# A state-space scan in tiles of 1024 steps instead of 512, with its C rows spread by DMA and its sums kept in PSUM

## The chip, the cores and the metric

One core of one Trainium2 chip runs the whole program. The metric is the device time of one execution in microseconds, the median of several runs. The engines named are TensorE (PE; its weight loads PEld), VectorE (DVE), ScalarE (ACT), GpSimd (POOL) and SyncE (SP), which issues DMAs. TensorE's clock is granted at one of two levels, 2.4 GHz (1.0 in the profile) or 1.2 GHz (0.5).

## The reference, cut to what matters

Eight images of 64 x 64 positions and 96 channels go through a convolution block with a selective scan, a linear attention without softmax and a feed-forward block with rounded numbers. The scan takes nearly all the time. L is 4096 steps, in four directions (rows, columns, and both backwards), D_INNER 192 channels, 16 states each:

```python
def step(h, inp):
    ul, dl, Bl, Cl = inp
    dA = jnp.exp(dl[..., None] * A)
    h = dA * h + (dl * ul)[..., None] * Bl[:, :, None, :]
    y = jnp.einsum('bkdn,bkn->bkd', h, Cl)
    return (h, y)
...
y = ys.transpose(1, 2, 3, 0)
return y + xs * Dk[None, :, :, None]
```

B, C and the rank-6 input of delta are projections of the convolved image; delta is a softplus. The results of the four directions are added at their positions, normalized, gated and projected back.

## The kernel before

**Units.** Channels are spread over partitions. Channels 0 to 127 of one state make a unit of 128 partitions: 16 units (half 0). The other 64 channels of two states share a unit: 8 units (half 1). So a tile of T = 512 steps has U = 24 units, a direction k has 8 tiles, an image 32 tiles and 768 units. Directions 1 and 3 run over columns, so a tile of the image or of y is strided there (`tile_of`, L286); in directions 2 and 3 the scan runs backwards. Tiles of one direction hand the state over; the first tile of a direction starts from 0.

**The stations of a unit u.**
- TensorE spreads the unit's row of B over the partitions: `spread_b` (L466 to 473), one bf16 matmul with a selecting matrix, into one of three PSUM banks, once the scan of unit u-3 is done. The C rows are spread the same way, two units at a time (`spread_c`, L475 to 484).
- ScalarE makes the decay exp(delta*A) (`decay`, L753) into a ring of three, and copies the C rows out of PSUM (`copy_c`, L760).
- VectorE multiplies the B row by delta*x in place in PSUM (`mult`, L1016) and scans (`scan`, L1029): h = da*h + x. Its order is mult u+1, scan u.
- POOL multiplies h with the C row (`product`, L1251), in SBUF.
- TensorE adds the products into the PSUM bank of y with a float32 identity (L495; a float32 matmul shows as two), for half 1 with a folding matrix (L497). Two more banks hold y, one the projections.
- After the last unit of a half, VectorE adds the bank to y in SBUF (`take_y`, L1049; L1043 in direction 0, together with the skip term).

**The next tile's inputs** are made between the units of the tile that runs. In each engine's program the places are written out by hand with the unit number v: TensorE projects at v 4 (`project`, L440 and L442), and delta's projection at 11 and 17 (`project_dt`, L453 and L454); ScalarE copies the projection and rounds it (L713, L718), copies the middle part (L722, L723), makes the softplus (L730, L732); POOL takes the rest (L1223) and multiplies delta by x (L1233); VectorE finishes the low part (`low`, L987, v 10) and delta (`finish_delta`, L996, v 14 and 20). delta, delta*x and the stack of B and C rows have two buffers.

**Around the scan.** Each engine has its own queue and works it in order; all waiting is by counting semaphores. After the scan of an image come its normalization, attention and feed-forward block, and with them, the convolution of the next image. At the end of that, the first projection of the next image is made inside the feed-forward loop (L645). SP loads and stores whole images only. `walk` (L311) runs the inner six tiles of a direction as a loop of three rounds.

## Time and profile before

| what | us |
|---|---|
| median of 3 runs | 14155.22 |
| lowest and highest | 14153.67, 14197.05 |
| span of the profiled execution | 14194.3 |
| busy VectorE, TensorE | 13140.7, 12121.3 |
| busy ScalarE, GpSimd | 9032.2, 8995.4 |
| scans with a starting value, 5376 of them | 6820.0 |
| mults, 6144 | 4147.3 |
| POOL's products, 6144 | 7924.9 |

The profiled execution takes 14194.3 us, 39.1 more than the median of the runs. Read it so: busy times say which engine is nearly full; the groups give durations of one; the timeline shows the distance from start to start, which is less than a printed duration where an instruction begins under the tail of the one before. Stretches of the timeline are named in microseconds from the start of the span.

### The profile page before, as it was taken

The page shows a single profiled execution, that of the slowest core. Times are in us where ns is not written, and L with a number is a line of the kernel's source. Part 1 is how long each engine was busy: PE and PEld are TensorE (multiplying, and loading weights), DVE is VectorE, ACT ScalarE, POOL GpSimd, SP SyncE. Part 2 cuts the span into 40 slices and gives each one's busy share as a digit, 9 for nine tenths or more (in the row PEclk, how much of TensorE's full clock was granted, in tenths as well). Part 3 has the DMA queues.
Part 4 walks back from the last instruction along what each step waited for, and adds up shares of the span by engine and source line. Part 5 has one row for each costly group of instructions (what it writes and reads, how often), then busy time and mean ns, then how long its engine had stood idle before and what let it go on. Part 6 is the DMA issues. An engine that isn't in the chain of part 4 may idle for free.

```text
span 14194.3 us, 167779 instructions
## 1 busy us (share of the span) xinstructions
PE 12121.3 (85%) x33072; PEld 4032.2 (28%) x33072; DVE 13140.7 (93%) x15420; ACT 9032.2 (64%) x12707; POOL 8995.4 (63%) x7108
## 2 busy tenths in 40 slices
PE   7888888888888898888888888888898888888887
PEld 2222332223322233222332223222233222322223
DVE  7999889997999978999799997999969999799997
ACT  5666566665666646666566665666646666566664
POOL 4777457774577735777457773677735777367773
PEclk9999999999999979999999999999979999899998
DMA  0000000000000000000000000000000000000000
GB/s 15 1 0 0 9 5 1 0 0 9 5 0 0 0 9 5 1 0 0 9 5 0 0 0 9 5 0 0 1 9 5 0 0 0 9 5 1 0 0 9
DMA packets 7779, 49.00 MB, mean 3 GB/s; under 512 B 2908, under 2 KB 3452, under 8 KB 3862
## 3 DMA queue, kind: packets, MB, share of 16 engines
q1 hardware_dynamic: 7030, 41.33, 0.8%
q14 instruction: 562, 4.60, 0.1%
q8 instruction: 187, 3.06, 0.1%
HBM read 28.74 MB, written 12.58 MB: 3 GB/s over the span
## 4 chain that ended last, share of the span: by engine, by line
issue 46%; POOL 33%; PE 13%; DVE 5%; POOLq 2%; ACT 1%; DVEq 0%; SPq 0%; DMA 0%; ACTq 0%
POOL cp L1251 29%; POOL both L1233 3%; PE ps L420 3%; DVE ps L1016 1%; DVE h L1029 1%; PE ps L572 1%; PE ps L571 1%; PE ps L556 1%; POOL dt L1223 1%; DVE ps L977 1%; PE ps L612 1%; PE ps L415 1%; POOLq L1249 1%; PE ps L545 1%; PE ps L546 1%
## 5 line engine op out<-in xcount | busy, mean ns | idle before, releaser
L1251 POOL TENSOR_TENSOR cp<-h,cp 128x512 f32<-128x512 f32 x6144 | 7924.9, 1293 | 3160.7 <-DVE h L1029 3126.7
L1029 DVE TENSOR_TENSOR_SCAN h<-da,h,ps 128x512 f32<-128x512 f32 x5376 | 6820.0, 1269 | 6.9
L753 ACT ACTIVATE da<-both,a_neg 128x512 f32<-128x512 f32 x6144 | 4423.8, 721 | 3433.3 <-DVE h L1029 3144.1
L1016 DVE TENSOR_TENSOR ps<-both,ps 128x512 f32<-128x512 f32 x6144 | 4147.3, 675 | 173.1 <-PE ps L472 135.3
L495 PE MATMUL ps<-cp,ident 128*128 128x512 f32 x8192 | 4227.6, 597 | 0.0
L472 PE MATMUL ps<-stack,sel_b 96*128 96x512 bf16 x6144 | 2410.7, 393 | 1798.1 <-DVE h L1029 1679.6
L760 ACT COPY cp<-ps 128x1024 f32<-128x1024 f32 x3072 | 3050.0, 993 | 63.1 <-PE ps L482 63.1
L497 PE MATMUL ps<-cp,fold 128*64 128x512 f32 x4096 | 2218.2, 624 | 16.2 <-POOL cp L1251 15.1
L472 PEld LDWEIGHTS ps<-stack,sel_b 96*128 96x128 bf16 x6144 | 590.1, 96 | 5663.0 <-DVE h L1029 5545.7
L482 PE MATMUL ps<-stack,sel_c 96*128 96x512 bf16 x6144 | 1870.3, 386 | 10.4 <-ACT cp L760 10.3
L495 PEld LDWEIGHTS ps<-cp,ident 128*128 128x128 f32 x8192 | 1591.3, 196 | 175.8 <-issue 15.8
L1276 POOL CAST y<-y 128x512 fp8e5<-128x512 f16 x192 | 116.9, 647 | 1740.0 <-DVE y L1189 1735.9
L482 PEld LDWEIGHTS ps<-stack,sel_c 96*128 96x128 bf16 x6144 | 518.4, 98 | 2043.2 <-issue 2022.7
L1029 DVE TENSOR_TENSOR_SCAN h<-da,ps 128x512 f32<-128x512 f32 x768 | 927.5, 1208 | 1.0
L977 DVE SCALAR_TENSOR_TENSOR ps<-cp,taps,ps 128x504 f32<-128x504 f32 (+2 forms) x640 | 462.6, 725 | 118.9 <-PE ps L425 50.2
L497 PEld LDWEIGHTS ps<-cp,fold 128*64 128x64 f32 x4096 | 396.1, 136 | 524.6 <-issue 465.3
L420 PE MATMUL ps<-padded,wconv 96*128 96x512 f32 x1024 | 501.2, 635 | 1.1 <-ACT xb L701 1.1
L1223 POOL TENSOR_TENSOR dt<-proj,stack 108x512 f32<-108x512 f32 x256 | 296.4, 1158 | 229.5 <-ACT stack L718 229.5
L1049 DVE TENSOR_TENSOR y<-y,ps 64x512 f32 (+3 forms) x384 | 407.2, 1060 | 23.4 <-PE ps L497 23.4
L442 PE MATMUL ps<-xb,wx 64*128 (+1 forms) x512 | 394.3, 854 | 0.0
L1233 POOL TENSOR_TENSOR both<-both,xa 128x512 f32<-128x512 f32 x256 | 358.5, 1400 | 45.1 <-DVE both L996 45.1
L996 DVE SCALAR_TENSOR_TENSOR both<-dt,ps 128x512 f32<-128x512 f32 x512 | 338.0, 660 | 38.7 <-ACT dt L732 38.7
(147 smaller groups left out, 7117.7 us busy)
## 6 DMA issues: line engine op xcount, KB each, us to landing
both<-in_x SPq DMA_DIRECT2D x8, 1536.0 KB, 9.6
h<-in_x SPq DMA_DIRECT2D x8, 1536.0 KB, 6.5
out<-h SPq DMA_DIRECT2D x8, 1536.0 KB, 5.1
y<-in_conv_w SPq DMA_DIRECT2D x1, 864.0 KB
sel_b<-in_sel_b SPq DMA_DIRECT2D x1, 576.0 KB
sel_c<-in_sel_c SPq DMA_DIRECT2D x1, 576.0 KB
xb<-in_w SPq DMA_DIRECT2D x2, 144.0 KB
wx<-in_wx SPq DMA_DIRECT2D x1, 256.0 KB
```

The costliest lines, as they stand in the source:

```text
L420: mm = pe.matmul(bank(acc), wconv[:, tap, cols], xn[:, c * RT + dy:c * RT + dy + RT, dx:dx + WW], start=(tap == PE_TAPS[0]), stop=False)
L472: pe.matmul(bank(BB + u % 3), sel_b[:, u, :], stack[0:96, par, :], start=True, stop=True).then_inc(b_ready, 1)
L482: m = pe.matmul(bank(CB + e), sel_c[:, u + e, :], stack[0:96, par, :], start=True, stop=True)
L495: m = pe.matmul(bank(YB), ident[:, :], p, start=(u == 0), stop=(u == U0 - 1))
L497: m = pe.matmul(ps[0:DH, YB + 1, :], fold[:, :], p, start=(u == U0), stop=(u == U - 1))
L753: act.activation(da[:, u % 3, :], delta[:, par, int(u >= U0), :], ACT.Exp, scale=a_neg[:, tile.k, u:u + 1]).then_inc(da_ready, 1)
L760: act.copy(cp[:, (u // 2) % 4, :, :], ps[:, CB:CB + 2, :]).then_inc(c_copied, 1)
L977: dve.scalar_tensor_tensor(out=dst, in0=src, scalar=taps[:, t, tap:tap + 1], in1=dst, op0=ALU.mult, op1=ALU.add).then_inc(conv_tap, 1)
L1016: dve.tensor_tensor(bank(BB + u % 3), du[:, par, int(u >= U0), :], bank(BB + u % 3), ALU.mult).then_inc(mult_done, 1)
L1029: dve.tensor_tensor_scan(scan_order(h[:, u, :], tile.k), scan_order(da[:, u % 3, :], tile.k), scan_order(bank(BB + u % 3), tile.k), 0.0 if ...
L1233: pool.tensor_tensor(shaped(du[:, par, half, :], k), shaped(delta[:, par, half, :], k), tile_of(xb if half else xa, slice(0, P), k, tile.p ...
L1251: pool.tensor_tensor(c_, h[:, u, :], c_, ALU.mult).then_inc(p_done, 1)
```

## The change

The scan's tile becomes 1024 steps (TS): 16 tiles and 384 units per image. Every instruction of the scan that had 512 columns has 1024, except on TensorE, where a matmul fills one bank of 512, so that each of its steps is made twice (q = 0, 1). PSUM is divided anew: two pairs of banks for B rows, a pair for projections, a pair for y, shared by both halves.

C rows no longer come from TensorE: SP stores B and C rows of the projection in DRAM (`store_bc`) and loads each C row back, repeated over the partitions (`load_c`), into a ring of eight. TensorE starts the bank pair of y with the y so far (`earlier_y`; in direction 0 with the skip term), so that ScalarE only copies it back (`take_y`). States live in a ring of four; ScalarE keeps their last column in `carry`. delta and delta*x have one buffer per half. VectorE's order is mult a, mult a+1, scan a, scan a+1. TensorE's sums lag 5 or 4 units behind (`summed_at`). The inner loops are written out. The feed-forward block's buffers move and its output goes to y0; the first projection of the next image comes after its loop.

The diff, cut to its core:

```diff
+TS = 1024
+NTS = L // TS
+RTS = TS // WW
+TILES = K * NTS
...
+UNITS = TILES * U
+HR, DR, CR = 4, 4, 8
...
-BB, CB, YB, MB = 0, 3, 5, 7
+MB, YB = 4, 6
...
+def summed_at(v):
+    if v < U0 // 2:
+        return v + 5
+    if v < U0:
+        return v + 4
+    return v + 5 if v < U0 + U1 // 2 else v + 4
...
+        work = sb("work", [P, HR + DR + CR, TS])
+        h = work[:, 0:HR, :]
+        da = work[:, HR:HR + DR, :]
+        cp = work[:, HR + DR:, :]
+        carry = sb("carry", [P, U])
+        both = sb("both", [P, 2, 2, TS])
...
+            def store_bc(b, tile):
+                sp.wait_ge(proj_copied, b * PER["proj_copied"] + tile.s + 1)
+                sp.sem_inc(passed, 1)
+                if tile.s >= 2:
+                    sp.wait_ge(p_done, b * PER["p_done"] + (tile.s - 1) * U)
+                sp.dma_start(bc[tile.s % 2], proj[0:2 * NS, :]).then_inc(bc_stored, 16)
...
+                if u < U0:
+                    sp.dma_start(dst, bc[tile.s % 2, row + u].partition_broadcast(P)).then_inc(loaded, 16)
+                else:
+                    n = row + u - U0
+                    sp.dma_start(dst[0:DH, :], bc[tile.s % 2, n].partition_broadcast(DH)).then_inc(loaded, 16)
+                    sp.dma_start(dst[DH:P, :], bc[tile.s % 2, n + U1].partition_broadcast(DH)).then_inc(loaded, 16)
+            def load_c(b, tile, u):
+                if u == 0:
+                    sp.wait_ge(bc_stored, b * PER["bc_stored"] + 16 * tile.s + 16)
+                    sp.sem_inc(passed, 1)
+                if tile.s * U + u >= CR:
+                    sp.wait_ge(y_summed, b * PER["y_summed"] + tile.s * U + u - CR + 1)
+                spread(cp[:, u % CR, :], tile, NS, u, c_loaded[u % CR])
...
+                store_bc(b, start)
+                for t in tiles:
+                    for u in range(U):
+                        load_c(b, t, u)
+                        if u == 12 and t.s + 1 < TILES:
+                            store_bc(b, tiles[t.s + 1])
+                sp.wait_ge(y_summed, b * PER["y_summed"] + UNITS)
...
-                if tile.first and tile.k == 0:
-                    pe.wait_ge(conv_act, m * PER["conv_act"] + 2)
+                if tile.s == 0:
+                    pe.wait_ge(conv_act, m * PER["conv_act"] + 16)
                     pe.wait_ge(in_copied, m * PER["in_copied"] + 16)
                 else:
                     pe.wait_ge(delta_ready, m * PER["delta_ready"] + tile.s * 2)
-                pe.matmul(bank(MB), wx0[:, tile.k, :], tile_of(xa, slice(0, P), tile.k, tile.pos),
-                          start=True, stop=False)
-                pe.matmul(bank(MB), wx1[:, tile.k, :], tile_of(xb, slice(0, DH), tile.k, tile.pos),
-                          start=False, stop=True).then_inc(proj_ready, 1)
...
+                for q in range(2):
+                    pe.matmul(bank(MB + q), wx0[:, tile.k, :], tile_of(xa, slice(0, P), tile.k, tile.pos, q, 2),
+                              start=True, stop=False)
+                    mm = pe.matmul(bank(MB + q), wx1[:, tile.k, :],
+                                   tile_of(xb, slice(0, DH), tile.k, tile.pos, q, 2), start=False, stop=True)
+                mm.then_inc(proj_ready, 1)
...
-                    if not (tile.first and tile.k == 0 and u < 3):
-                        pe.wait_ge(scan_done, b * PER["scan_done"] + tile.s * U + u - 2)
-                    pe.matmul(bank(BB + u % 3), sel_b[:, u, :], stack[0:96, par, :],
-                              start=True, stop=True).then_inc(b_ready, 1)
...
-                    for e in range(2):
-                        m = pe.matmul(bank(CB + e), sel_c[:, u + e, :], stack[0:96, par, :],
-                                      start=True, stop=True)
-                    m.then_inc(c_ready, 1)
+                    if freed is not None:
+                        pe.wait_ge(scan_done, b * PER["scan_done"] + freed + 1)
+                    for q in range(2):
+                        m = pe.matmul(bank(2 * (u % 2) + q), sel_b[:, u, :],
+                                      stack[0:96, tile.s % 2, q * T:(q + 1) * T], start=True, stop=True)
+                    m.then_inc(b_ready, 1)
...
+                def earlier_y(tile, half):
+                    rows = slice(0, DH) if half else slice(0, P)
+                    buf, w_ = ((xb if half else xa, dskip[rows, half, rows]) if tile.k == 0
+                               else (y1 if half else y0, ident[rows, rows]))
+                    for q in range(2):
+                        pe.matmul(ps[rows, YB + q, :], w_, tile_of(buf, rows, tile.k, tile.pos, q, 2),
+                                  start=True, stop=False)
...
-                    if u == 0 and not (tile.first and tile.k == 0):
-                        pe.wait_ge(y_taken, b * PER["y_taken"] + tile.s * 2 - 1)
-                    if u == U0 and not (tile.first and tile.k == 0):
-                        pe.wait_ge(y_taken, b * PER["y_taken"] + tile.s * 2)
+                    half = half_of(u)
+                    if u in (0, U0):
+                        if tile.s * 2 + half > 0:
+                            pe.wait_ge(y_taken, b * PER["y_taken"] + tile.s * 2 + half)
+                        pe.sem_inc(passed, 1)
+                        earlier_y(tile, half)
                     pe.wait_ge(p_done, b * PER["p_done"] + tile.s * U + u + 1)
-                    p = cp[:, (u // 2) % 4, u % 2, :]
-                    if u < U0:
-                        m = pe.matmul(bank(YB), ident[:, :], p, start=(u == 0), stop=(u == U0 - 1))
-                    else:
-                        m = pe.matmul(ps[0:DH, YB + 1, :], fold[:, :], p, start=(u == U0), stop=(u == U - 1))
+                    for q in range(2):
+                        p = cp[:, u % CR, q * T:(q + 1) * T]
+                        if half == 0:
+                            m = pe.matmul(bank(YB + q), ident[:, :], p, start=False, stop=(u == U0 - 1))
+                        else:
+                            m = pe.matmul(ps[0:DH, YB + q, :], fold[:, :], p, start=False, stop=(u == U - 1))
                     m.then_inc(y_summed, 1)
...
+                def step(v):
+                    t, u = unit(v)
+                    if u is not None:
+                        tn_, un = unit(v + 2)
+                        if tn_ is not None:
+                            spread_b(tn_, un, v)
+                    for lag in (5, 4):
+                        tn_, un = unit(v - lag)
+                        if tn_ is not None and summed_at(un) == un + lag:
+                            sum_y(tn_, un)
...
+                for tile in tiles:
+                    nxt = tiles[tile.s + 1] if tile.s + 1 < TILES else None
+                    for v in range(U):
+                        step(tile.s * U + v)
                         if nxt is not None:
                             if v == 4:
                                 project(b, nxt)
-                            if v == 11:
-                                project_dt(b, nxt, 1 - par, 0)
-                            if v == 17:
-                                project_dt(b, nxt, 1 - par, 1)
-                        slot(v, lambda n: (tile, n, par) if n < U else (nxt, n - U, 1 - par))
-                walk(pe, prologue, body)
...
+                            if v == 12:
+                                project_dt(b, nxt, 0)
+                            if v == 18:
+                                project_dt(b, nxt, 1)
...
+                def take_y(tile, half):
+                    act.wait_ge(y_summed, b * PER["y_summed"] + tile.s * U + (U if half else U0))
+                    if tile.s == 0:
+                        act.wait_ge(states_free, b * PER["states_free"] + 1)
+                    rows = slice(0, DH) if half else slice(0, P)
+                    act.copy(tile_of(y1 if half else y0, rows, tile.k, tile.pos),
+                             shaped(pair(YB, DH if half else P), tile.k)).then_inc(y_taken, 1)
...
+                        t, u = unit(tile.s * U + v + 2)
+                        if t is not None:
+                            decay(t, u)
...
+                            t, u = unit(tile.s * U + v - 2)
+                            if t is not None:
+                                keep_states(t, u)
...
-                                take_projection(b, nxt, 1 - par)
-                            if v == 9:
-                                middle(b, nxt, 1 - par)
-                            if v == 13:
+                                take_projection(b, nxt)
+                            if v == 8:
+                                middle(b, nxt)
+                            if v == 14:
                                 softplus(b, nxt, 0)
                             if v == 19:
                                 softplus(b, nxt, 1)
-                        slot(v, (t, u, p))
...
+                        if v == 5 and prv is not None:
+                            take_y(prv, 1)
+                        if v == 21:
+                            take_y(tile, 0)
+                take_y(tiles[-1], 1)
...
-                    dve.tensor_tensor(bank(BB + u % 3), du[:, par, int(u >= U0), :], bank(BB + u % 3),
-                                      ALU.mult).then_inc(mult_done, 1)
+                    x_ = pair(2 * (u % 2))
+                    dve.tensor_tensor(x_, du[:, half_of(u), :], x_, ALU.mult).then_inc(mult_done, 1)
...
+                    g = tile.s * U + u
+                    x_ = pair(2 * (u % 2))
+                    dve.wait_ge(mult_done, b * PER["mult_done"] + g + 1)
+                    dve.wait_ge(da_ready, b * PER["da_ready"] + g + 1)
+                    if g >= HR:
+                        dve.wait_ge(p_done, b * PER["p_done"] + g - HR + 1)
+                        before, ub = unit(g - HR)
+                        if not before.last:
+                            dve.wait_ge(carried, b * PER["carried"] + before.carries + ub // 2 + 1)
                     dve.tensor_tensor_scan(
-                        scan_order(h[:, u, :], tile.k), scan_order(da[:, u % 3, :], tile.k),
-                        scan_order(bank(BB + u % 3), tile.k),
-                        0.0 if tile.first else h[:, u, last:last + 1],
-                        ALU.mult, ALU.add).then_inc(scan_done, 1)
...
-                def take_y(tile, half):
...
-                    if k == 0:
-                        dve.scalar_tensor_tensor(
-                            out=acc, in0=tile_of(xb if half else xa, slice(0, n), k, tile.pos),
-                            scalar=dsum[0:n, half:half + 1], in1=new, op0=ALU.mult, op1=ALU.add)\
-                            .then_inc(y_taken, 1)
-                    else:
-                        dve.wait_ge(y_taken, b * PER["y_taken"] + tile.s * 2 + half)
-                        dve.tensor_tensor(acc, acc, new, ALU.add).then_inc(y_taken, 1)
...
+                        scan_order(h[:, u % HR, :], tile.k), scan_order(da[:, u % DR, :], tile.k), scan_order(x_, tile.k),
+                        0.0 if tile.first else carry[:, u:u + 1], ALU.mult, ALU.add).then_inc(scan_done, 1)
...
+                    for a in range(0, U, 2):
+                        mult(tile, a)
+                        mult(tile, a + 1)
                         if nxt is not None:
-                            if v == 10:
-                                low(b, nxt, 1 - par)
-                            if v in (14, 20):
-                                finish_delta(b, nxt, 1 - par, v // 20)
-                        if v == 21:
-                            take_y(tile, 0)
-                    take_y(tile, 1)
-                walk(dve, prologue, body)
+                            if a == 10:
+                                low(b, nxt)
+                            if a == 18:
+                                finish_delta(b, nxt, 0)
+                        scan(tile, a)
+                        scan(tile, a + 1)
+                    if nxt is not None:
```

## Rows read from the trace of the kernel before

**Rows 1.** The page, part 1: busy us, share of the span, instructions of each engine.
```profile
PE 12121.3 (85%) x33072; PEld 4032.2 (28%) x33072; DVE 13140.7 (93%) x15420; ACT 9032.2 (64%) x12707; POOL 8995.4 (63%) x7108
```

**Rows 2.** The waits: engine, tile, line, releaser; us in total, times, longest us.
```profile
DVE ps L1016 <- PE ps L472: 135.3, 179, 3.6
```

**Rows 3.** Groups by line and form: out<-in xcount | busy us, mean ns | idle before, releaser.
```profile
L1251 POOL TENSOR_TENSOR cp<-h,cp 128x512 f32<-128x512 f32 x6144 | 7924.9, 1293 | 3160.7 <-DVE h L1029 3126.7 <-ACT cp L760 21.9
...
L1029 DVE TENSOR_TENSOR_SCAN h<-da,h,ps 128x512 f32<-128x512 f32 x5376 | 6820.0, 1269 | 6.9
...
L1016 DVE TENSOR_TENSOR ps<-both,ps 128x512 f32<-128x512 f32 x6144 | 4147.3, 675 | 173.1 <-PE ps L472 135.3 <-issue 29.2
L760 ACT COPY cp<-ps 128x1024 f32<-128x1024 f32 x3072 | 3050.0, 993 | 63.1 <-PE ps L482 63.1
...
L1029 DVE TENSOR_TENSOR_SCAN h<-da,ps 128x512 f32<-128x512 f32 x768 | 927.5, 1208 | 1.0
...
L1137 DVE TENSOR_TENSOR h<-h,da 128x1536 f32<-128x1536 f32 x32 | 56.3, 1759 | 22.1 <-ACT da L818 22.1
...
L1049 DVE TENSOR_TENSOR y<-y,ps 64x512 f32 x144 | 153.0, 1062 | 0.0
```

**Rows 4.** Timeline of VectorE in direction 1: start us, us, instruction, idle before it.
```profile
2327.36 1.27 DVE L1029 TENSOR_TENSOR_SCAN h<-da,h,ps 128x512 f32<-128x512 f32 x1
2328.55 0.67 DVE L1016 TENSOR_TENSOR ps<-both,ps 128x512 f32<-128x512 f32 x1
2329.13 1.27 DVE L1029 TENSOR_TENSOR_SCAN h<-da,h,ps 128x512 f32<-128x512 f32 x1
...
2337.43 0.70 DVE L1016 TENSOR_TENSOR ps<-both,ps 128x512 f32<-128x512 f32 x1 [0.54 <-PE ps L472]
```

**Rows 5.** Timeline of TensorE: the same stretch, then a projection of direction 2.
```profile
2327.24 1.07 PE L497 MATMUL ps<-cp,fold 128*64 128x512 f32 x2
2328.24 0.60 PE L482 MATMUL ps<-stack,sel_c 96*128 96x512 bf16 x2
2328.69 0.39 PE L472 MATMUL ps<-stack,sel_b 96*128 96x512 bf16 x1
...
2333.31 1.87 PE L440 MATMUL ps<-xa,wx 128*128 x2
...
2337.01 0.39 PE L472 MATMUL ps<-stack,sel_b 96*128 96x512 bf16 x1
2337.23 1.02 PE L495 MATMUL ps<-cp,ident 128*128 128x512 f32 x2
2338.09 0.59 PE L482 MATMUL ps<-stack,sel_c 96*128 96x512 bf16 x2
...
2711.36 1.02 PE L440 MATMUL ps<-xa,wx 128*128 x2
...
2713.36 0.39 PE L472 MATMUL ps<-stack,sel_b 96*128 96x512 bf16 x1
```

**Rows 6.** Timeline of TensorE around a fall of the clock.
```profile
2183.69 0.39 PE L472 MATMUL ps<-stack,sel_b 96*128 96x512 bf16 x1 [1.04 <-DVE h L1029]
2184.01 1.87 PE L497 MATMUL ps<-cp,fold 128*64 128x512 f32 x2
```

**Rows 7.** Windows there: busy PE, PEld, DVE, ACT, POOL; PEclk, DMA share, GB/s.
```profile
2180.70:2184.10 3.40, 1.93 (x6) 0.47 (x6) 3.40 (x5) 2.05 (x3) 2.81 (x3) 1.00 0.00 0
2184.10:2187.50 3.40, 3.40 (x6) 0.68 (x7) 3.26 (x5) 1.55 (x3) 2.42 (x3) 0.51 0.00 0
```

**Rows 8.** Windows during the loads at the start; last columns: PEclk, DMA share, GB/s.
```profile
9.00:11.00 2.00, 0.00 (x0) 0.00 (x0) 0.00 (x0) 0.00 (x0) 0.00 (x0) 1.00 1.01 240
12.00:14.00 2.00, 0.00 (x0) 0.00 (x0) 0.00 (x0) 0.00 (x0) 0.00 (x0) 1.00 1.02 244
```

**Rows 9.** Timeline at an image's start: first projection, first two mults.
```profile
3637.21 1.08 PE L440 MATMUL ps<-xa,wx 128*128 128x512 f32 x2
...
3654.13 1.29 DVE L1016 TENSOR_TENSOR ps<-both,ps 128x512 f32<-128x512 f32 x2 [3.68 <-issue]
```

More of the change, by code:

```diff
@@ L49 @@
 PW = WW + 2
-LAG = 2
-FIRST = 4
 JH = J // 2
@@ new lines, in keep_states @@
+                def keep_states(tile, u):
+                    if not tile.last:
+                        act.wait_ge(scan_done, b * PER["scan_done"] + tile.s * U + u + 2)
+                        last = TS - 1 if tile.k < 2 else 0
+                        act.copy(carry[:, u:u + 2], h[:, u % HR:u % HR + 2, last]).then_inc(carried, 1)
+                def take_y(tile, half):
[5 more added lines that the diff above has]
+                             shaped(pair(YB, DH if half else P), tile.k)).then_inc(y_taken, 1)
@@ L1251, in product @@
-                    pool.tensor_tensor(c_, h[:, u, :], c_, ALU.mult).then_inc(p_done, 1)
-                def prologue(tile):
-                    for v in range(FIRST):
-                        product(tile, v)
-                def body(tile, par, nxt):
-                    for v, u, t, p in units(tile, par, nxt):
-                        if t is not None:
-                            product(t, u)
-                        if nxt is not None and v == 6:
-                            rests(b, nxt, 1 - par)
-                        if nxt is not None and v in (15, 21):
-                            delta_x(b, nxt, 1 - par, v // 21)
@@ L1266, in image @@
-                walk(pool, prologue, body)
+                    c_ = cp[:, u % CR, :]
+                    pool.tensor_tensor(c_, h[:, u % HR, :], c_, ALU.mult).then_inc(p_done, 1)
+                for tile in tiles:
+                    nxt = tiles[tile.s + 1] if tile.s + 1 < TILES else None
+                    for v in range(U):
+                        product(tile, v)
+                        if nxt is not None:
+                            if v == 7:
+                                rests(b, nxt)
+                            if v == 18:
+                                delta_x(b, nxt, 0)
+                            if v == 23:
+                                delta_x(b, nxt, 1)
```

355 lines of the change are left out of this document (145 added, 210 removed).

## The prediction

> **What bounds the kernel now.** I read the busy shares first: VectorE 93%, TensorE 85% [rows 1]. Then the waits: VectorE stood 135 us in all behind TensorE's B rows, and almost never behind anything else [rows 2], while POOL idled 3161 us and ScalarE's C copy is a side task [rows 3]. So VectorE's instruction stream sets the time. (The chain of waits names POOL's product most often; that only follows each scan, so I do not use it.) In the timeline a unit of 512 steps costs VectorE 1.77 us: scan to mult 1.19, mult to the next scan 0.58 [rows 4]. The printed 1.27 and 0.67 overlap by about 0.09, so I count from start to start. A difference of 0.3% (43 us) is about what a measurement can tell from no change.
>
> **VectorE's own work, per image.** There are 768 units of 512 now, 384 of 1024 after. Lengthening a mult by 512 elements: 1536 elements take 1759 ns and 512 take 675 [rows 3], so 0.54 us per 512; 0.58 becomes 1.12. The trace has no longer scan. It can add at most its whole 1.19 (bound 2.38). For the other bound: 0.05 of the mult is fixed, and a scan without starting value is 0.06 shorter (1208 against 1269 [rows 3]), so 0.11 is fixed and 1.08 is streaming, just two elements' time per step. I take 2.26. The Trainium skill (DVE: opcode table, instruction layouts, handler registers and perf-mode slots, Feedback) says that the built-in tensor_tensor_scan runs at half throughput; the trace agrees, with 1.08 against 0.54. Now: 576 x 1.77 + 192 x 1.71 (first tiles, no starting value) = 1348 us. After, one tile in four is a first one: 288 x 3.38 + 96 x 3.32 = 1292. Saved 56 (at the upper bound, 2.38, only 10).
> The y additions leave VectorE: 48 per image at 1.06 [rows 3] and 16 of direction 0 at about 0.7, less the overlap: 57 saved. low and finish_delta halve in number and double in length: 8 saved. The old wait for B rows, 135/8 = 17, is replaced by what follows.
>
> **TensorE's new schedule, the deciding term.** Now three banks of B rows are ahead; after, two pairs. VectorE does mult a, mult a+1, scan a, scan a+1 and then needs pair a+2 at once and pair a+3 one mult later. TensorE may write pair a+3 only after scan a+1, and in its order this stands behind everything of step a. Its prices, start to start [rows 5]: B row of 512 0.22, so 0.44; sum through ident 0.86 per 512, 1.72; through fold 1.00, 2.0; a projection of 512 2.00 contiguous and 3.70 in directions 1 and 3, whose columns are strided, so 4.0 and 7.4; earlier_y 1.7 to 2.0, or strided (half of 3.70 per 512) 3.7; project_dt four bf16 passes, 0.88. TensorE starts 0.14 after VectorE's next instruction does (2328.55 to 2328.69), and a mult starts 0.42 after its last B pass does (2337.01 to 2337.43 [rows 4, 5]), so 0.64 after the start of two.
> Count from the time when scan a ends its slot. Mult a+3 could start at 2.26 + 1.12 = 3.38, so TensorE must be free by 2.74. An ordinary even step ends at 0.14 + 0.44 + 1.72 = 2.30, with fold at 2.68: no stall. But the change puts extra work into even steps:
> - step 4, the next tile's projection: free at 4.58, stall 1.84; strided 7.98, stall 5.24; where the tile itself is strided too, its earlier_y at step 5 delays the following pair by another 1.2.
> - step 12, two sums and project_dt: 4.90, stall 2.16. Step 18, a sum and project_dt: 3.18, stall 0.44. Step 24, which is step 0 of the next tile, two fold sums: 4.68, stall 1.94.
> - step 21 with strided earlier_y: 0.7 at mult 1 of the next tile.
> Per image: 7 x 1.84 + 8 x 5.24 + 8 x 1.2 + 15 x 2.16 + 15 x 0.44 + 15 x 1.94 + 7 x 0.7 = 135 us. The same mechanism is visible now, in small: a strided projection stalls mult by 0.54 [rows 4, 5] although three banks are ahead. If a reason that I miss hides it, the term is 0; it could be 20% larger if each step starts later than 0.14.
>
> **TensorE's clock.** The old stream fills TensorE rather evenly. In the new one an ordinary pair lasts 6.76 and TensorE is done at 4.55, so it idles 2.3 us before the next; 3.4 to 3.8 us where low or finish_delta lengthens the pair, and around step 20, which has no sum, it has 0.44 of work in 4.6. In the trace the granted clock was 1.00 while TensorE did single B rows and one fold pass and idled 1.04 us, and in the stretch that follows it was 0.51 (1.2 GHz for all but a sliver) [rows 6, 7]; there a fold sum took 1.87 instead of 1.07. At that level a step's sum costs up to 1.7 more, which lands on mult a+3 less the 0.44 of slack. I count three falls per tile (step 20 surely, the long pairs mostly, some ordinary ones) at 1.3 each: 4 us per tile, 64 per image. Bounds: none, 0; a fall before nearly each of eight pairs, 8 x 1.3 x 16 = 166. The Trainium skill (TensorE: Matmul & The Clock Gate, HAM oscillation) wants long idle gaps avoided and would leave gaps like these warm; by it this term would be 0, the first rival below. Here the measured fall after 1.04 us decides for me.
>
> **The rest, per image.** C copies leave ScalarE (3050 us [rows 3]) and it takes y, the carried states and decays of 1024: decays run two units ahead, so this costs nothing (64% busy now [rows 1]). Its one tight place is take_y before step 21 in strided tiles; I leave that to the range. POOL at 2 x 1.29 = 2.6 per unit at most stays under 3.38, with four state buffers; rests and delta_x fit into the spare 0.8 per unit. SP's new queue: each C row is 512 KB in 128 rows of 4 KB, wanted every 3.38 us. The one broadcast load of this trace (the convolution weights, under way at 9 to 14 us) ran in a stretch of 240 to 244 GB/s with the engines' share at 1.0 [rows 8]; so a row takes 2.2 us. It is issued after y_summed of the unit eight before, more than 6 us ahead of its product, and the product itself may be late by 8 before scan u+4 waits. SP stands in that wait with the next rows and store_bc queued behind it; store_bc has a tile's half to spare. Hidden; if not, it is a rival. The start of an image: the projection now waits for the last convolution and comes after the loop, and project, copies, rests, middle, low, softplus and delta run at 1024. Now it is 16.9 us from the projection to the first mult [rows 9]; the later start adds 5, doubled streaming 9. Draining one longer unit adds 3, the first projection at low clock 4. Together +21.
>
> **Sum.** Per image -56 - 57 - 8 - 17 + 135 + 64 + 21 = +82; eight images +656. The profiled execution spans 14194 and the median of the runs is 14155, 39 less. So 14194 + 656 - 39 = 14811; I say 14810.
>
> **Rivals.**
> - The clock holds (chance 0.22). Everything else as above: +18 per image, 14155 + 144 = 14299, still slower. For it: overall TensorE share stays near two thirds, and many denser stretches of the present trace held 1.00. Against: [rows 6, 7].
> - Faster (0.14): late B rows hurt nobody, because pair a+2 is ready and TensorE catches up during scans. Then -56 - 57 - 8 - 17 + 21 = -117 per image: 14155 - 936 = 13219. It decides from the point where step a ends before 2.74; for it speaks that VectorE idles only 173 us now and TensorE's load falls, since the C spreading is gone. Against: the order within TensorE's queue is fixed, and the 0.54 stall shows that such a burst is seen. Half-hidden bursts with a steady clock (-4 x 12 per image) would also lie here.
> - The C rows are late (0.06): if 128 reads of one row go at half of 240 GB/s, a unit takes 4.4 us: 384 x 4.4 = 1690 per image against 1494 now (my sum: 1348 + 64 + 65 + 17), +196 and +21: about 15890.
> - The clock stays at 1.2 GHz for long parts (0.04). Then TensorE needs 0.88 + 3.44 per unit and more in the bursts, about 133 per tile: 2130 per image, 19 ms if it held throughout. Against: at the image's start the clock returned once TensorE was kept full, and at half clock it would be kept full.
> - My forecast, bursts and some falls: 0.54; its own range is 14450 to 15300.
>
> **How the numbers follow.** The likeliest case gives 14810. With the clock holding and bursts 20% smaller: 14299 - 8 x 27 = 14080, just below the low end, which I set at 14150; with eight falls a tile instead of three (+816) and scans nearer their upper bound: 15600. That leaves out the faster case and the two worst, about 0.2. Chances: faster by over 0.3% 0.16, within 0.3% 0.05, slower by over 0.3% 0.79.
>
> **What would show it.** Scans of 1024 at 2.26 start to start and mults at 1.12; VectorE's idle before mult behind TensorE's B rows near 135 to 200 us per image, sitting at units 3, 7, 15 (and 21) of a tile, and the largest, 5 us, at unit 7 of tiles before a strided one. Dips of the granted clock inside the scan stage, several per tile. DMA share about 0.6 with few waits of POOL for cp. What would make me wrong: mults that start on time in those places, or POOL waiting for DMA.

## The result and the profile after

The changed kernel takes 15599.19 us (median of 4, 15554.68 to 15629.59), the kernel before took 14176.13 (median of 4 in the same comparison). The ratio is 1.098, 95% interval 1.092 to 1.104: slower by 9.8%. Forecast were 14810, or 4.6% slower, and a range that ends at 15600, practically at the measured time. So the sign was right and the size was half of the true one. The likeliest case had a range of its own, 14450 to 15300, and the measured time lies outside it.

The page of the changed kernel, first its busy shares as in [rows 1], then the granted clock in 40 slices; the mean clock fell from 0.958 to 0.837.
```profile
span 15552.9 us, 105160 instructions
...
PE 12259.8 (79%) x27952; PEld 4227.4 (27%) x27952; DVE 12199.1 (78%) x8382; ACT 5734.9 (37%) x6947; POOL 8212.9 (53%) x3652
...
PEclk8888788887888878888788887888888888788886
...
q1 hardware_dynamic: 471814, 1668.40, 33.5%
```
VectorE lost 942 us of work and the program became 1359 us longer. TensorE is busy for the same time as before although it lost 5120 matmuls, because many of them now run at half clock. The waits of VectorE that answer to [rows 2] (engine, tile, line, releaser; us in total, times, longest):
```profile
DVE ps L1075 <- PE ps L526: 2030.8, 1117, 6.5
DVE y L1111 <- PE ps L590: 296.5, 64, 20.0
```
135 us have become 2031. This is the new bound: VectorE's mults stand behind TensorE's B rows. The second line is the normalization between images; it returns below. The groups by form that answer to [rows 3]:
```profile
L1075 DVE TENSOR_TENSOR ps<-both,ps 128x1024 f32<-128x1024 f32 x3072 | 3702.7, 1218 | 2032.1 <-PE ps L526 2030.8
L1087 DVE TENSOR_TENSOR_SCAN work<-work,carry,ps 128x1024 f32<-128x1024 f32 x2304 | 5275.1, 2331 | 2.8
L1087 DVE TENSOR_TENSOR_SCAN work<-work,ps 128x1024 f32<-128x1024 f32 x768 | 1711.7, 2270 | 1.0
```
Every idle microsecond of the scan stage stands ahead of the mult; the scans never wait. Start to start a scan takes 2.24 to 2.26 (2.18 to 2.20 in a direction's first tile), a mult 1.12.

One stall in the timeline (start us, us, instruction, idle before it), direction 1, VectorE:
```profile
2635.01 4.58 DVE L1087 TENSOR_TENSOR_SCAN work<-work,carry,ps 128x1024 f32<-128x1024 f32 x2
2639.50 1.21 DVE L1075 TENSOR_TENSOR ps<-both,ps 128x1024 f32<-128x1024 f32 x1
2646.40 1.23 DVE L1075 TENSOR_TENSOR ps<-both,ps 128x1024 f32<-128x1024 f32 x1 [5.69 <-PE ps L526]
```
and TensorE in the same stretch:
```profile
2637.41 0.61 PE L526 MATMUL ps<-stack,sel_b 96*128 96x512 bf16 x2 [1.71 <-DVE work L1087]
2637.85 1.88 PE L491 MATMUL ps<-xa,wx 128*128 128x512 f32 x2
2639.66 1.96 PE L493 MATMUL ps<-xb,wx 64*128 64x512 f32 x2
2641.55 1.96 PE L491 MATMUL ps<-xa,wx 128*128 128x512 f32 x2
2643.44 1.96 PE L493 MATMUL ps<-xb,wx 64*128 64x512 f32 x2
2645.33 1.03 PE L526 MATMUL ps<-stack,sel_b 96*128 96x512 bf16 x2
```
TensorE is idle 1.71 us, writes the pair of unit 6 (0.61), and then has 7.5 us of strided projection ahead of the pair of unit 7, which mult 7 needs. That pair takes 1.03: the clock has fallen meanwhile. It is step 4 of the prediction, at its place and near its size (5.69 us idle, 5.24 forecast).

How a whole image went, from the records of scans and mults (a stage runs from the first mult to the last scan's end): the scan stage took 1612.6 us on average against 1498.5 before, +114.1. Between two stages 318.8 against 264.6, +54.2; after the last stage and before the first, +52 and +14. 8 x 114.1 + 7 x 54.2 + 66 = 1358, the difference of the spans (15552.9 against 14194.3).

The stretch between two images in windows (busy us and count of PE, PEld, DVE, ACT, POOL; then granted clock, DMA share, GB/s); the last scan ends at 5658.2, the first mult of the next image starts at 5984.0:
```profile
5661.00:5672.00 11.00, 11.00 (x26) 3.52 (x25) 0.00 (x0) 0.00 (x0) 0.00 (x0) 0.98 0.00 0
5676.00:5773.00 97.00, 96.23 (x108) 24.37 (x108) 34.81 (x51) 30.79 (x54) 0.00 (x0) 0.50 0.06 26
5954.00:5984.00 30.00, 13.62 (x20) 3.26 (x20) 5.54 (x7) 12.21 (x13) 6.23 (x3) 0.52 0.52 199
5984.00:6016.00 32.00, 18.16 (x27) 5.09 (x27) 25.46 (x16) 12.64 (x15) 15.23 (x8) 0.50 0.00 1
```
In the normalization TensorE works without a pause for 97 us, and at 1.2 GHz. Six of the seven stretches between images are of this long kind and take 324 to 326 us, the other one is of a short kind and takes 279. The kernel before knows both kinds too, 248 to 252 us in five of seven and 297 or 298 in two. Its windows, one normalization of each kind:
```profile
3409.00:3505.00 96.00, 92.77 (x249) 47.42 (x248) 48.05 (x72) 40.30 (x85) 0.00 (x0) 0.81 0.04 16
...
5164.00:5260.00 96.00, 95.22 (x111) 24.49 (x111) 35.30 (x52) 31.40 (x56) 0.00 (x0) 0.50 0.04 16
```
The short kind is not wholly at 2.4 GHz either, as its 0.81 shows; the prediction asks for neither.

### The profile page after: what moved, and what is told of

It is laid out like the page before. It is cut to its first block, busy times and chain, and to the rows that moved or that the text cites. A ratio compares the mean times of both kernels' runs of the same rounds, so it can differ in the third digit from the quotient of the medians.

```text
span 15552.9 us, 105160 instructions
## 1 busy us (share of the span) xinstructions
PE 12259.8 (79%) x27952; PEld 4227.4 (27%) x27952; DVE 12199.1 (78%) x8382; ACT 5734.9 (37%) x6947; POOL 8212.9 (53%) x3652
## 4 chain that ended last, share of the span: by engine, by line
PE 39%; issue 26%; DVE 19%; POOL 13%; ACT 2%; DMA 1%; DVEq 1%; POOLq 0%; SPq 0%; ACTq 0%
DVE work L1087 13%; POOL work L1281 12%; PE ps L553 7%; PE ps L551 7%; PE ps L526 6%; PE ps L536 4%; DVE ps L1075 2%; PE ps L493 2%; DVE ps L1036 2%; PE ps L491 2%; PE ps L606 2%; PE ps L622 1%; PE ps L621 1%; DMA work<-bc 1%; PE ps L507 1%
## 5 line engine op out<-in xcount | busy, mean ns | idle before, releaser
L1281 POOL TENSOR_TENSOR work<-work 128x1024 f32<-128x1024 f32 x3072 | 7179.1, 2356 | 4871.0 <-DVE work L1087 4865.2
L1075 DVE TENSOR_TENSOR ps<-both,ps 128x1024 f32<-128x1024 f32 x3072 | 3702.7, 1218 | 2032.1 <-PE ps L526 2030.8
L1087 DVE TENSOR_TENSOR_SCAN work<-work,carry,ps 128x1024 f32<-128x1024 f32 x2304 | 5275.1, 2331 | 2.8
L802 ACT ACTIVATE work<-both,a_neg 128x1024 f32<-128x1024 f32 x3072 | 3495.5, 1145 | 4067.2 <-DVE work L1087 4053.3
L551 PE MATMUL ps<-work,ident 128*128 128x512 f32 x8192 | 4287.0, 652 | 0.0
L553 PE MATMUL ps<-work,fold 128*64 128x512 f32 x4096 | 2397.2, 723 | 0.0
L551 PEld LDWEIGHTS ps<-work,ident 128*128 128x128 f32 x8192 | 1698.3, 207 | 1606.4 <-issue 1352.8
L1087 DVE TENSOR_TENSOR_SCAN work<-work,ps 128x1024 f32<-128x1024 f32 x768 | 1711.7, 2270 | 1.0
L553 PEld LDWEIGHTS ps<-work,fold 128*64 128x64 f32 x4096 | 577.2, 160 | 1505.8 <-issue 1459.5
L536 PE MATMUL ps<-y,ident 128*128 128x512 f32 (+1 forms) x768 | 657.2, 994 | 0.0
```

The source lines that it names most:

```text
L536: pe.matmul(ps[rows, YB + q, :], w_, tile_of(buf, rows, tile.k, tile.pos, q, 2), start=True, stop=False)
L551: m = pe.matmul(bank(YB + q), ident[:, :], p, start=False, stop=(u == U0 - 1))
L553: m = pe.matmul(ps[0:DH, YB + q, :], fold[:, :], p, start=False, stop=(u == U - 1))
L802: act.activation(da[:, u % DR, :], src, ACT.Exp, scale=scale).then_inc(da_ready, 1)
L1075: dve.tensor_tensor(x_, du[:, half_of(u), :], x_, ALU.mult).then_inc(mult_done, 1)
L1087: dve.tensor_tensor_scan(scan_order(h[:, u % HR, :], tile.k), scan_order(da[:, u % DR, :], tile.k), scan_order(x_, tile.k), 0.0 if tile.fi ...
```

## The experiments

Theory: bursts of TensorE work in even steps delay the next odd unit's B rows, and in the thin steps between them the clock falls and makes ordinary steps late too. The rival within it: it is nearly all the one, or nearly all the other. Idle time per unit is the start of a mult less the end of VectorE's instruction before it, summed over an image. A step is thin when TensorE has little work and much idle time in it; a fall is a change of the granted clock from 1.0 to 0.5 within the scan stage. A kernel without an interval behind its time was executed once; four executions of the changed kernel lie within 0.5%, and the kernel before had a median of 14203 to 14207 beside these kernels.

**moved_bursts: the same work, in odd steps.**
```
 summed_at: doubled sums   v == 12, 24        ->  v == 13, 25
 project(b, nxt)           v == 4 (whole)     ->  v == 3 (half 0), v == 7 (half 1)
 project_dt(.., 0 / 1)     v == 12 / 18       ->  v == 13 / 19
 take_projection, middle   v == 6, 8          ->  v == 9, 11
 rests, low, softplus 1    v == 7, 10, 19     ->  v == 9, 12, 22
```


> The changed kernel with TensorE's extra work taken out of the even steps: the steps with two sums are 13 and 25 instead of 12 and 24, project_dt comes at 13 and 19, the next tile's projection is cut into halves at steps 3 and 7 (and what hangs on it on ScalarE, POOL and VectorE two to four steps later). The amount of work is the same. If bursts in even steps hold VectorE one for one (my theory), its idle time behind B rows falls from 254 us per image to 60 to 120, the stalls at units 3, 7 and 15 go, and the time falls from 15.55 ms to 14.1 to 14.5 ms. If the low clock is the cause by itself and bursts are harmless at 2.4 GHz, the stalls only move to other units and the time stays over 15.2 ms. If the depth of two pairs is what costs, nothing changes.

13840.22 us (13834.00 to 13850.28); ratio to the kernel before 0.975 [0.970, 0.980]. Not one instruction is added or removed against the changed kernel. Its mults by form:
```profile
L1080 DVE TENSOR_TENSOR ps<-both,ps 128x1024 f32<-128x1024 f32 x3072 | 3660.5, 1218 | 671.1 <-PE ps L529 665.1
```
The wait falls from 2031 to 665, the scan stage from 1612.6 to 1438, falls of the clock in the scan stage from 5.0 to 3.1 per tile, and all stretches between images take 277 to 280. Those stretches, and one of the same kind after the last image, are also why the time lies below the 14.1 ms that was the lower end of the expectation: the 174 us per image of the scan stage alone would have given about 14.2 ms. The placement inside TensorE's queue turns a loss of 9.8% into a gain of 2.5%.

**project_alone and others_alone: the two halves of it.** A first try, only_project, split the projection but left low before scan 10:

> The changed kernel with only one of its bursts moved: the next tile's projection is split in two halves, in steps 3 and 7 in place of both in step 4. Two fold sums at step 24 and the two dt projections stay in even steps. The stall before unit 7 was 3.96 us on average in the changed kernel, 63 us per image. Theory (each burst stalls by itself): that stall goes nearly whole, some 10 to 15 us per image come back at units 5 and 9, the other stalls stay; about 50 us per image less, 15200. Rival (the stalls share one clock: taking a burst away thins TensorE out further and the clock falls more at the others): less than 25 us per image gained, above 15400. Between images nothing changes, about 326 us.

15745.35 us, ratio 1.108 [1.104, 1.112]: slower than the unedited change, and neither theory had that. The waits name the reason:
```profile
DVE ps L1079 <- PE ps L529: 1707.8, 1180, 3.2
DVE stack L1050 <- ACT stack L778: 573.4, 128, 15.3
```
Unit 7's stall was gone, but low now waited for ScalarE's middle, which I had moved later: 573 us, 107 in the changed kernel. The next one takes low to scan 12.

> As only_project, but what follows the projection goes with it as in moved_bursts (middle in ScalarE's step 11, low on VectorE before scan 12). In only_project low stayed before scan 10 and waited 3.6 us in each tile for middle (573 us in all against 107), which hid the gain. The doubled sums and dt projections stay in even steps. Theory (each burst stalls by itself): the scan stage of an image falls from 1612 to about 1570, since unit 7's stall of 63 us goes and some 20 us come back around units 5, 6 and 13; with unchanged stretches between images (326 us) about 15220. Rival (the clock makes the stalls trade places): a scan stage of 1600 or more.

15228.23 us, scan stage 1570.9 (-42), as expected. Unit 7: 63 to 0 us per image; but unit 15 rises from 36 to 63.

> The complement of project_alone: the doubled fold sums and both dt projections move to odd steps, the next tile's projection stays whole in step 4. Theory (each burst stalls by itself): the stalls at units 0, 1, 3, 13, 15 and 21 fall as in moved_bursts, together about 90 us per image, and unit 7 keeps its 3.9; scan stage about 1522, time 14700 to 14900. If the parts add up, the savings of this kernel and of project_alone make the 172 us per image of moved_bursts; if they share the clock, the two together save clearly less than 172 (say 135) or others_alone alone saves most of it.

14349.55 us, scan stage 1502.6 (-110), better than expected. Unit 15: 36 to 0, unit 3: 36 to 10, unit 21: 29 to 8; unit 7 keeps 64. All seven stretches between images are of the short kind, which neither theory had said. 42 + 110 = 152 of the 174 of moved_bursts: mostly additive, and 22 come only with both.

**no_stride: the size of one burst.** It leaves the order of pixels out of the projection (directions 1 and 3 project the wrong ones).
```
-  tile_of(xa, slice(0, P), tile.k, tile.pos, q, 2)
+  tile_of(xa, slice(0, P), 0, tile.pos, q, 2)          # xb likewise
```


> The changed kernel with the projection reading contiguous columns in every direction, so it projects the wrong pixels in directions 1 and 3; nothing else is changed. A strided projection is 3.4 us longer than a contiguous one, eight tiles per image have one. Theory (the burst's length lands on the next mult whole): the stall before unit 7 falls by 2 to 3.4 us in tiles before a strided one, 16 to 27 us per image, 15380 to 15470. Rival (the burst overlaps something else, or the clock sets the stall): under 8 us per image, 15540 or more.

15191.3 us. The stall before unit 7 fell from 5.7 to 5.9 us to 1.9 to 2.3 in the tiles ahead of a strided one: the burst lasts 4.1 us in place of 7.5, and the pair of B rows behind it no longer runs at the low clock. That is 29.7 us per image, and the scan stage lost 29, a little above the theory's upper end. The time fell further than the 15380 expected, because three stretches between images are of the short kind in place of one and the end after the last image is 41 us shorter.

**fill_odd and fill_even: the clock, without moving anything.** Zero matmuls of 0.22 us each are put into thin steps, into the y sum that is open there (they add zero). The six of step 20 go into the bank that the B row overwrites right after.
```
+  FILL = {7: 8, 9: 8, 11: 8, 15: 8, 17: 8, 19: 8, 23: 5, 1: 5, 3: 5, 13: 4}   # and 6 in step 20
...
+  for _ in range(n):
+      pe.matmul(ps[0:rows, YB, :], zer[:, 0:rows], stack[0:96, tile.s % 2, 0:T], start=False, stop=False)
```


> The changed kernel plus idle work for TensorE: eight bf16 passes with zero weights (1.76 us at full clock, they add nothing to y) in each ordinary odd step, fewer in the fold steps and six in step 20, all in stretches in which TensorE idled. If the clock falls because of those stretches and a fall costs about 1.3 us, the falls drop from 5 per tile to 1 or none, the stalls at units 5, 9, 11 and 13 go, idle behind B rows falls from 254 to about 150 us per image (the bursts stay) and the time is about 14.7 ms. If the clock is a symptom that costs nothing, the time stays at 15.55 ms or rises by the added work.

14872.06 us, 700 faster by adding work. Falls 5.0 to 1.9 per tile (1 or none was expected), idle time before mults 254 to 170 per image. What is left is the bursts, and sits where they are: unit 3 27.5, unit 7 64.2, unit 9 8.2, unit 15 35.8, unit 21 8.6, unit 1 8.1. One fall is left in many tiles, where low lengthens a pair; TensorE in that place:
```profile
6239.84 1.88 PE L565 MATMUL ps<-work,ident 128*128 128x512 f32 x4
6243.66 0.60 PE L531 MATMUL ps<-stack,sel_b 96*128 96x512 bf16 x2 [1.94 <-DVE work L1102]
6244.10 3.23 PE L565 MATMUL ps<-work,ident 128*128 128x512 f32 x4
```
The same four passes take 1.88 before and 3.23 after an idle time of 1.94; mult 13 is then 1.18 late.

> The same eight zero passes, but in the even steps 2, 6, 8, 10, 14, 16 and 22. By the theory of bursts 1.76 less 0.44 of slack lands on the next mult but one in each of these steps save 22, which finish_delta covers: 6 x 1.3 = 8 us per tile, +125 us per image, about 16.5 ms, less whatever a higher clock gives back (up to 0.6 ms). If TensorE's place in its queue does not matter and only its total does, it equals the run with the fill in odd steps.

The same filler, 8 in steps 2, 6, 8, 10, 14, 16 and 22 instead: 17526.09 us, more than expected. Idle time 490 per image; mult 5, 9, 11, 17 and 19, late by less than 1 us on average before, are now some 2 to 3 us late. An even step has no room, an odd one has; the clock falls more often as well (7.1 per tile), which nothing here explains further.

**fill_end and fill_after_end: between images.**
```
+  if v >= UNITS - 5: 7 zero matmuls      # fill_end only
+  after the last step: 8 zero matmuls    # both
```


> Zero passes only in the last tile's steps from 19 on and in the drain before the normalization (some 60 per image, into the free projection bank). If the long stretch at 1.2 GHz after the scan (99 us, in 6 of 7 gaps between images) is set off by the short fall around the scan's end, the gaps shrink from 326 to about 280 us and the time by 0.3 ms to about 15.25 ms; the scan stage stays at 1612 us. If the normalization slows for another reason, the gaps stay at 326 us.

15300.92 us: all seven stretches take 287 to 289, scan stage unchanged (1611).

> The changed kernel with 8 zero matmuls after the last sum of an image and nothing else; fill_end also had 7 in each of the last steps and took 289 us between images in place of 326. Theory (what counts is that TensorE is idle while ScalarE takes the last y, just ahead of the normalization's matmuls): 280 to 290 us between images, scan stage 1612, time about 15270 to 15330. Rival (the thin last steps count, in which VectorE's scans run out): 320 us or more between images, 15550 to 15600.

15245.45 us: 279 to 281 in all seven, scan stage 1612. Eight matmuls, 1.9 us, save 45 us per stretch. TensorE in that place, first the filler kernel, then the changed one:
```profile
5574.23 16.61 PE L554 MATMUL ps<-work,fold 128*64 128x512 f32 x32
5590.78 1.90 PE L586 MATMUL ps<-stack,zer 96*128 96x512 bf16 x8
5592.84 1.13 PE L592 MATMUL ps<-y,ones_d 128*128 128x512 f32 x2 [0.16 <-ACT y L820]
```
```profile
5655.99 16.62 PE L553 MATMUL ps<-work,fold 128*64 128x512 f32 x32
5674.57 1.61 PE L589 MATMUL ps<-y,ones_d 128*128 128x512 f32 x2 [1.95 <-ACT y L817]
5676.11 2.07 PE L590 MATMUL ps<-y,ones_d 64*128 64x512 f32 x2
```
So the idle time of 1.95 us, in which ScalarE takes the last y, is needed for the long kind: with it filled, the clock stays up. By itself it does not decide: moved_bursts has the same 1.95 there,
```profile
5055.66 1.12 PE L594 MATMUL ps<-y,ones_d 128*128 128x512 f32 x2 [1.95 <-ACT y L822]
5056.72 1.12 PE L595 MATMUL ps<-y,ones_d 64*128 64x512 f32 x2
```
and keeps the clock. A clock that is up before it does not decide either: in fill_odd it stands at 1.00 for the 70 us ahead of the same idle time, and all seven stretches are long (322 to 324). What decides was not settled.

**more_load: do the C rows have room?** A second, unused load beside each: 75% more traffic.
```
+  sp.dma_start(spare[:, r, :], bc[tile.s % 2, n, 0:768].partition_broadcast(P)).then_inc(spared[r], 16)
```


> The changed kernel with a second, unused broadcast load beside each C row: the first 768 elements of the same row over 128 partitions into a spare buffer, 75% more traffic, nobody but the queue waits for it. Theory (C rows have room to spare: at the 240 GB/s of the one broadcast load of the kernel before, 896 KB take 3.7 us, a unit lasts 4.2): no wait of POOL for DMA to speak of, time within 0.7% of 15599, DMA share near 55%. Rival (the 3.7 us to landing of one row is its rate, 140 GB/s): a unit would take 6.4 us, POOL waits for its rows in most units, about 22 ms.

15620.71 us, 0.1% from the changed kernel. The queue's share and POOL's wait for its rows:
```profile
q1 hardware_dynamic: 914182, 2876.55, 60.9%
```
```profile
POOL work L1290 <- DMA work<-bc: 8.2, 4, 2.1
```
The slices of the page reach 228 GB/s, and POOL waits for a row four times in 3072 units. The rival of late C rows falls with room to spare.

**moved_fill and moved_fill_end: the best version.** The odd-step filler, thinned out, on top of moved_bursts.
```
+  FILL = {9: 8, 11: 8, 15: 8, 17: 8, 23: 5}   # and 6 in step 20
```


> The kernel of moved_bursts, in which bursts of TensorE sit in odd steps, plus zero matmuls (8 each in steps 9, 11, 15, 17, 5 in step 23, 6 in step 20) where VectorE has slack for them. Theory (the stall that is left, 84 us per image, comes from the clock falling in thin steps, not from work in the wrong place): the clock falls less, the idle time before mult goes to about 45 us per image, the time from 13840 to about 13530, granted clock above 0.92. Rival (what is left is TensorE's own order, and each added matmul only makes it later): idle 84 us or more, time 13840 or above it. A third: the filled steps hold but the unfilled ones fall instead, idle 60 to 84, 13650 to 13840.

13865.92 us, ratio 0.976 [0.972, 0.980], no gain over moved_bursts, where 13530 was expected. Yet the scan stage fell to 1409 (-29; idle 84 to 57, falls 3.1 to 1.8 per tile). Four stretches between images had turned into the long kind, 324 in place of 279, and ate it. With the fillers of fill_end as well:

> moved_fill with the fillers of fill_end too: 7 zero matmuls in each of the last steps of an image and 8 after the last sum. moved_fill gained 26 us per image in the scan stage over moved_bursts (1409 against 1438) but four of its seven stretches between images took 324 us in place of 279. Theory (those four have the normalization at 1.2 GHz because TensorE runs dry at the end of the scans; the filler prevents it at a cost of some 9 us, as in fill_end): all seven at 280 to 290, time about 13740 to 13780. Rival (the filler does nothing for it, or the scan stage loses what the ends gain): 13830 or more.

13724.16 us, ratio to the kernel before 0.968 [0.962, 0.973]: all stretches at 288 to 291, scan stage 1411. It beats both kernels. Its busy shares and its wait:
```profile
PE 12321.8 (90%) x34024; PEld 4535.7 (33%) x34024; DVE 12145.0 (89%) x8383; ACT 5750.1 (42%) x6947; POOL 8217.3 (60%) x3652
```
```profile
L1100 DVE TENSOR_TENSOR ps<-both,ps 128x1024 f32<-128x1024 f32 x3072 | 3638.4, 1215 | 467.6 <-PE ps L534 460.8
```

## Why the size was missed

**VectorE's own work: right.** The prediction saves 56 + 57 + 8 of work and 17 of old waiting, 138 per image. The scan stage became 114.1 longer with 254 us of stalls, and 254 - 138 = 116. Scan and mult came out at the 2.26 and 1.12 that were taken, and VectorE's busy time fell by 942 / 8 = 118 per image (121 forecast). The Trainium skill's half throughput for the built-in scan (DVE: opcode table, instruction layouts, handler registers and perf-mode slots, Feedback) holds for 1024 elements as for 512: 2.26 - 1.19 = 1.07 us for 512 more, against 0.54 of a mult.

**TensorE's bursts: right in place, slightly small.** 135 forecast (its terms, added again, make 137). fill_odd, with most falls gone, shows 152 in the same six places. Single ones: before unit 7 1.90 contiguous and 5.8 strided (forecast 1.84 and 5.24, where about 0.4 of the difference is the pair of B rows at the low clock; the first tile of an image, at the low clock, has 6.1 with a contiguous one), unit 15 2.38 (2.16), unit 3 1.83 (1.94), unit 21 0.57 (0.44). +17 per image.

**The clock in the scan stage: a step that failed, by its number of falls.** Three falls a tile at 1.3, 64 per image, were forecast. Of the 254 us, 254 - 152 = 102 belong to no burst; with the 5.0 falls per tile that were counted, 102 / (16 x 5.0) = 1.28 each. So the price holds on average; it isn't one fixed price, for fill_odd removes 84 us together with 3.1 of the falls per tile, 1.7 each. The step that failed is "step 20 surely, the long pairs mostly, some ordinary ones". Of 640 falls in 128 tiles, counted by the pair of units in which they lie, 104 are in pair 20 and 87 and 85 in the two long pairs (10 and 18), together 2.2 per tile and much as forecast. The "some" are the other 364, 2.8 per tile: 96 in pair 2, 69 in pair 6, 68 in pair 0, 55 in pair 8, 42 in pair 16, the rest in three others. Stalls alone do not explain them: between a late mult 3 and the next odd mult the clock fell in 96 of 120 cases, between a late mult 7, the latest of all, and the next in none of 120. Why it falls just where it does stays open. fill_odd shows that filling thin steps, and nothing else, removes most of the cost. This step is worth +38 per image.

The Trainium skill (TensorE: Matmul & The Clock Gate, A second HAM failure mode: psum-queue depth-cycling) tells of short idle times between groups of matmuls that make the clock go back and forth; the traces here agree, with 5.0 falls per tile. The last idle time ahead of a fall was about 1.7 to 1.9 us in 349 of the 640 and 2.2 us or less in 499, yet 284 idle times of 1.7 to 1.9 us were not the last ahead of one. I had weighed its section on long gaps instead; the trace decided against that one in the forecast, and rightly.

**Between images: the other step that failed.** "The rest, +21" took the clock there for what it was before. Measured: +54. With the clock up it is 279 against 252, +27, near the forecast; the other 27 are normalizations at 1.2 GHz, 47 us in six of seven stretches instead of two of seven. This adds 33 per image with the ends of the program. fill_after_end shows this cause by itself: 326 to 281. The long kind was in the trace of before, and a table of the stretches between images would have shown it. It comes once more after the last image, which accounts for most of the 52 us there.

In sum 17 + 38 + 33 = 88 per image; eight times that is 704, and the program became 1359 - 656 = 703 longer than forecast. That the time still fell at the end of the whole range is luck: the 15600 was made of eight falls a tile and slower scans (and 14810 + 816 alone is already 15626), while there were 5.0 falls, the scans came as forecast, and the stretches between images were in no bound.

**The rivals.** Clock holds: false, 5.0 falls per tile. Faster because TensorE catches up during scans: false for the order as written, and the decision point given for it (TensorE free by 2.74 after an even step) was the right one: moved_bursts brings every even step under it, and lands on the faster side, though at 13840, not 13219, since 84 us of stalls per image remain. C rows late: false (more_load). A row took 3.7 us from issue to landing, not 2.2, which stayed hidden; the DMA share came out at 0.34 of the span (0.40 in the scan stage), not 0.6, as the queue moved more than the 240 GB/s that the forecast took (356 GB/s at a share of 1.02 from 2637 to 2638). Low clock for long parts: not in the scan stage, but for the normalization it was true.

## What to carry to other kernels

When a change cuts the number of buffers that one engine fills ahead of another, go through the filling engine's queue step by step and give each its latest finish; extra work goes into the steps with slack. Here the same instructions in other places were worth 1759 us. Where the filling engine is TensorE, count falls of its clock in every step and not only in those that look thin, and look at every stage of the program for a stretch that may tip into the lower clock, not just at the one that was changed. And compare the length of each repeated stage separately: moved_fill's two effects of opposite sign are invisible in its total.

## What was unexpected of the hardware

TensorE, kept busy for 96.2 of 97 us by the normalization, stayed at 1.2 GHz (granted clock 0.50) throughout, in the changed kernel and, in two of seven stretches, in the one before. With the same matmuls and the same 1.95 us of idle time before them other kernels kept 2.4 GHz at the start of the stretch. Being busy did not by itself bring the clock back within these 97 us. Nor did it keep it: in the stall shown above TensorE has no idle time after 2637.41, and its clock still falls within the strided projection (windows, columns as before):
```profile
2640.00:2642.00 2.00, 2.00 (x3) 0.30 (x2) 0.71 (x1) 0.00 (x0) 2.00 (x1) 1.00 0.00 0
2643.50:2645.30 1.80, 1.80 (x3) 0.23 (x2) 0.00 (x0) 0.00 (x0) 0.00 (x0) 0.65 0.00 0
2645.30:2647.00 1.70, 1.70 (x4) 0.81 (x4) 0.60 (x1) 1.41 (x2) 0.00 (x0) 0.50 0.00 0
```
The strided passes themselves hardly notice. A pair of them takes 1.81 to 1.89 us at 1.00; in the same stall of an earlier tile two pairs ran wholly at 0.50 and took 2.0 from start to start:
```profile
2537.28 2.07 PE L491 MATMUL ps<-xa,wx 128*128 128x512 f32 x2
2539.29 2.07 PE L493 MATMUL ps<-xb,wx 64*128 64x512 f32 x2
...
2537.00:2541.00 4.00, 4.00 (x5) 1.00 (x4) 0.00 (x0) 0.00 (x0) 0.74 (x1) 0.50 0.00 0
```
Contiguous pairs go from 1.05 to 2.0. The pair of B rows behind the strided ones takes 1.03 in place of 0.61. So a strided projection costs its burst and may leave the low clock to the step behind it; in no_stride the falls were 4.5 per tile in place of 5.0. And useless matmuls paid: 1.9 us of them ahead of the normalization saved 45, and those of fill_odd 700 us in all.
